# Expert stage: every low half on GpSimd, four units of lead instead of three, inserted steps moved

## What was changed

GpSimd makes the low half of every unit, with one semaphore for all of them, and VectorE makes none. The first product runs four units ahead of the second. Several inserted steps get other positions; since ScalarE's positions are counted from `u - AHEAD`, they shift with the lead too. ScalarE makes the high half of unit u-2 ahead of the silu of unit u, where it made that of u-1 behind it. TensorE gets 16 products of 128x128 by 128x512 into `bankY`, which nothing reads, between the turn of the first routing weights and the first product of unit 2.

```diff
--- before.py
+++ after.py
@@ -97,13 +97,13 @@
              for c in (2 * h, 2 * h + 1)]
 UNITS = 2 * NC * E1
 HALF = 2 * E1
-AHEAD = 3
+AHEAD = 4
 HB, HH = 4, 3
 OUT_AT = [UNITS - 14, UNITS - 12, UNITS - 6]
-ROUTE_AT = [5, 6, 8, 10, 11]
-SQUARE_AT, VAR_AT, ROOT_AT, RMS_AT = 1, 2, 2, 2
-HIGH_AT, LOW_AT, LOGITS_AT, EXP_AT = 3, 4, 4, 6
-TURN_AT, MOVE_AT = (12, 14), (13, 15)
+ROUTE_AT = [5, 7, 9, 10, 11]
+SQUARE_AT, VAR_AT, ROOT_AT, RMS_AT = 1, 1, 1, 2
+HIGH_AT, LOW_AT, LOGITS_AT, EXP_AT = 3, 4, 2, 6
+TURN_AT, MOVE_AT = (11, 13), (12, 15)
 SLOTS_W = NT + 3
 TAIL_AT = 11
 
@@ -271,7 +271,7 @@
             "w_hi", "w_lo", "dchain", "pchain")}
         E = {n: sem("e_" + n) for n in (
             "xn", "xn_hi", "xn_lo", "logits", "exp_in", "exp_out", "weights_ready", "cw_turned", "cw_moved", "cw_stored",
-            "pre", "act", "hid_w", "hid_hi", "hid_lo_even", "hid_lo_odd", "y", "z")}
+            "pre", "act", "hid_w", "hid_hi", "hid_lo", "y", "z")}
         cw_spread = [[sem(f"e_cw_spread{slot}_{e}") for e in range(E1)] for slot in range(2)]
         x_final = sem("x_final")
 
@@ -313,7 +313,7 @@
         def need_low(eng, u):
 
             if u >= 0:
-                eng.wait_ge(E["hid_lo_odd" if u % 2 else "hid_lo_even"], u // 2 + 1)
+                eng.wait_ge(E["hid_lo"], u + 1)
 
         def q_bank(n):
 
@@ -528,10 +528,10 @@
             for i in range(NT):
                 spread_keys(i, i % 2)
 
-            for u in range(1, UNITS, 2):
+            for u in range(UNITS):
                 pool.wait_ge(E["hid_hi"], u + 1)
                 pool.tensor_tensor(hidh[:, u % HH, 1, :], hid[:, u % HB, :], hidh[:, u % HH, 0, :], ALU.subtract)\
-                    .then_inc(E["hid_lo_odd"], 1)
+                    .then_inc(E["hid_lo"], 1)
 
         @block.tensor
         def _(pe):
@@ -1015,6 +1015,11 @@
                            start=(e == 0 and n == 0), stop=(e == E1 - 1 and n == 5))
                 m.then_inc(E["y"], 1)
 
+            def keep_dense(n):
+
+                for i in range(n):
+                    mm(bankY[:], w1h[:, 0, 0:P], w2h[:, 0, 0:CH], start=True, stop=True)
+
             out_product(2)
             out_product(3)
             logits(0, 0)
@@ -1029,7 +1034,9 @@
             var(4, 3)
             turn_weights(0, 0)
             turn_weights(0, 1)
+            keep_dense(16)
             first_product(2)
+            first_product(3)
 
             for u in range(UNITS):
                 k, h, s = next_half(u)
@@ -1336,7 +1343,7 @@
                 need(act, E["y"], u - HH + 1)
                 A(hidh[:, u % HH, 0, :], hid[:, u % HB, :], ACT.Copy).then_inc(E["hid_hi"], 1)
 
-            for u in range(UNITS + 1):
+            for u in range(UNITS + 2):
                 k, h, s = next_half(u - AHEAD) if u < UNITS else (0, 0, -1)
                 if s == SQUARE_AT and k == 1:
                     square(5, 2 * h)
@@ -1355,10 +1362,10 @@
                 if u - AHEAD - 1 in OUT_AT:
                     rows_out(OUT_AT.index(u - AHEAD - 1))
 
+                if u >= 2:
+                    hidden_high(u - 2)
                 if 2 <= u < UNITS:
                     silu(u)
-                if u >= 1:
-                    hidden_high(u - 1)
             rows_out(NC - 1)
 
         def add_ffn(dve, V, c):
@@ -1788,11 +1795,6 @@
                                 cbw[u // E1 % 2][:, u % E1, :].unsqueeze(1).broadcast_to([P, 2, CH]), ALU.mult)\
                     .then_inc(E["hid_w"], 1)
 
-            def hidden_low(u):
-                dve.wait_ge(E["hid_hi"], u + 1)
-                V.tensor_tensor(hidh[:, u % HH, 1, :], hid[:, u % HB, :], hidh[:, u % HH, 0, :], ALU.subtract)\
-                    .then_inc(E["hid_lo_even"], 1)
-
             weigh_hidden(0)
             weigh_hidden(1)
             for u in range(UNITS):
@@ -1811,8 +1813,6 @@
                 if u in OUT_AT:
                     final(OUT_AT.index(u))
 
-                if u % 2 == 0:
-                    hidden_low(u)
                 if u + 2 < UNITS:
                     weigh_hidden(u + 2)
             add_mixed(2 * NC - 1)
```

## The computation

```python
for _ in range(2):                                   # LOOPS
    x = rmsnorm(z, norm_w).reshape(T, D)             # T = 2048, D = 128
    combine = combine_weights(x, w_macro, w_micro)   # two softmaxes, top 2 of 4 groups, top 1 of 2
    h = silu(einsum('td,efd->tef', x, w1))           # 8 experts, F = 256
    y = einsum('tef,edf->ted', h, w2)
    z = z + einsum('ted,te->td', y, combine)
```

## The kernel as it stood

| | |
|---|---|
| median of 3 runs | 689.97 us (689.48 to 693.58) |
| profiled execution, time | 692.22 us |
| its span | 690.5 us |
| PE (TensorE) busy | 610.3 us, 88% |
| ACT (ScalarE) busy | 452.6 us, 66% |
| DVE (VectorE) busy | 444.4 us, 64% |
| POOL (GpSimd) busy | 330.0 us, 48% |
| mean granted TensorE clock | 0.970 |

### Its profile

How to read it: one execution, slowest core, us unless ns; L and a number is a source line. 1 busy time by engine, 2 the same in 40 slices (tenths; PEclk the granted TensorE clock), 3 DMA queues, 4 the chain that set the end, 5 groups by cost and what they waited for, 6 DMA issues and landing times.

```text
span 690.5 us, 11081 instructions
## 1 busy us (share of the span) xinstructions
PE 610.3 (88%) x4211; PEld 247.7 (36%) x4211; DVE 444.4 (64%) x533; ACT 452.6 (66%) x807; POOL 330.0 (48%) x341
## 2 busy tenths in 40 slices
PE   8798899999999999998976989986898988989996
PEld 6353222322222222222224435542343433434442
DVE  1676757676766767660027667756687697688764
ACT  4564657576767676767644466576686986887774
POOL 3073577678787777878820034200234244234342
PEclk9999999999999999999996999988899999999999
DMA  8224062000000000000030000000701601600701
GB/s 209 46 50 92 1 140 46 2 1 1 1 2 1 2 1 2 1 1 2 1 121 1 0 1 2 3 1 9 237 1 53 193 0 32 216 0 13 248 16 30
DMA packets 21460, 30.79 MB, mean 45 GB/s; under 512 B 4592, under 2 KB 9312, under 8 KB 21024
## 3 DMA queue, kind: packets, MB, share of 16 engines
q1 hardware_dynamic: 21408, 30.09, 15.4%
HBM read 22.55 MB, written 1.18 MB: 34 GB/s over the span
## 4 chain that ended last, share of the span: by engine, by line
PE 49%; DVE 25%; ACT 13%; issue 8%; DMA 3%; POOL 2%; POOLq 0%; ACTq 0%; DVEq 0%
DVE part_max L1483 8%; PE bank L726 7%; PE bankY L742 6%; PE stT L999 5%; PE bankM L759 4%; PE bank L1014 4%; DVE hid L1787 4%; PE stT L693 3%; PE stT L697 3%; DVE part_max L1478 2%; ACT probs L1133 2%; ACT hT L1133 2%; DMA w<-cw_rows 2%; ACT hidh L1337 2%; DVE row_max L1490 1%
## 5 line engine op out<-in xcount | busy, mean ns | idle before, releaser
L1483 DVE TENSOR_REDUCE part_max<-stT 128x4 f32<-128x2048 f32 (+2 forms) x80 | 147.7, 1863 | 72.4 <-PE stT L693 46.6
L533 POOL TENSOR_TENSOR hidh<-hid,hidh 128x1024 f16<-128x1024 f32 x32 | 72.5, 2265 | 168.2 <-ACT hidh L1337 168.2
L1133 ACT ACTIVATE probs<-bank 128x512 f32<-128x512 f32 (+2 forms) x256 | 112.6, 494 | 58.3 <-PE bank L726 56.4
L726 PE MATMUL bank<-q_st,lat 97*128 97x512 f16 (+3 forms) x384 | 104.2, 336 | 7.1 <-ACT probs L1133 2.1
L999 PE MATMUL stT<-xnh,w1h 128*128 128x512 f16 x384 | 94.7, 384 | 17.4 <-DVE hid L1787 17.3
L1014 PE MATMUL bank<-hidh,w2h 128*128 128x512 f16 x384 | 93.4, 379 | 4.6 <-DVE hidh L1793 2.5
L1337 ACT ACTIVATE hidh<-hid 128x1024 f16<-128x1024 f32 x64 | 67.1, 1049 | 21.3 <-DVE hid L1787 21.0
L1326 ACT ACTIVATE stT<-stT 128x1024 f32<-128x1024 f32 x64 | 64.5, 1009 | 24.2 <-PE stT L999 23.9
L498 POOL TENSOR_TENSOR probs<-probs 128x768 f32<-128x768 f32 (+1 forms) x32 | 67.2, 2099 | 23.2 <-PE bankY L742 23.2
L726 PEld LDWEIGHTS bank<-q_st,lat 97*128 97x128 f16 x384 | 29.2, 97 | 117.6 <-ACT probs L1133 65.6
L999 PEld LDWEIGHTS stT<-xnh,w1h 128*128 128x128 f16 x384 | 36.4, 99 | 68.9 <-DVE hid L1787 24.3
(11 more groups left out here) (288 smaller groups left out, 904.7 us busy)
## 6 DMA issues: line engine op xcount, KB each, us to landing
w<-cw_rows SPq DMA_DIRECT2D x32, 256.0 KB, 4.9
cb<-cw_rows SPq DMA_DIRECT2D x32, 256.0 KB, 5.2
q_st<-xc SPq DMA_DIRECT2D x8, 256.0 KB, 5.1
w<-in_w SPq DMA_DIRECT2D x2, 1024.0 KB, 5.8
x_rows<-in_x SPq DMA_DIRECT2D x4, 256.0 KB, 3.5
q_st<-q_hi SPq DMA_DIRECT2D x16, 64.0 KB, 2.0
q_st<-q_hi SPq DMA_DIRECT2D x8, 128.0 KB, 2.4
q_st<-sq SPq DMA_DIRECT2D x4, 256.0 KB, 5.2
```

The source lines that it names most:

```text
L533: pool.tensor_tensor(hidh[:, u % HH, 1, :], hid[:, u % HB, :], hidh[:, u % HH, 0, :], ALU.subtract)\
L726: mm(bank[e % 2][:, 0:CH - q0], lat[0:97, bq * L + kb * P:bq * L + (kb + 1) * P], q_st[0:97, GR * g + j, c * CH + q0:(c + 1) * CH], start= ...
L1133: A(probs_of(t)[:, j, 0:width], bank[e % 2][:, 0:width], ACT.Exp).then_inc(S["exp_done"], 1)
L1483: last = V.tensor_reduce(part_max[:, :, u:u + 1], heads_max[:, :, at:at + width], AX.X, ALU.max)
```

## A guess before measuring

TensorE was taken to bound the expert stage while nothing is inserted. Some 7 us from shorter VectorE queues and about 1.4 at the start, less 3.5 and some latency, were netted as 5 to 6 us less: 684.5 us, range 679 to 690.5.

## Timing with the edit

The kernel now needs 0.72% more time.

The changed kernel is slower: 695.34 us (median of 11 runs) against 691.72 us for the kernel before beside it (11 runs), a ratio of 1.0072, 95% interval 1.0046 to 1.0098. The ratio is taken over all runs; the two medians alone give 1.0052.

The account below looks back on a forecast made before the run.

Parts of the forecast that it names:

- shorter VectorE queues remove some 7: Expert stage, 500 to 640 us: taking 39 us of subtractions off VectorE removes some 7 of TensorE's 13.8 idle us.
- the latency at the start: Stage's start: GpSimd's 1 us more of latency takes back some of what the added products save.
- The danger named: Expert stage: VectorE's traffic stretches GpSimd's subtraction to 2.6 us or more, GpSimd paces the stage, about 695 us; slower by over 1%: 0.10.
- A fourth unit of lead: Expert stage: four more half-units of TensorE work before the second product, about 5 us, cover a low half 1.05 us slower.
- The spreading of routing weights stays: Expert stage: about 4 of TensorE's 13.8 idle us are left to this spreading, in its place against the first products.
- A first product at full clock saves 1.4 us, and the filling lies in the wait: Stage's start: added products fill the wait for the first routing weights; a full-clock first product saves about 1.4 us.
- 3.5 us for square, root and logits closer together: ScalarE and TensorE, two second-loop halves: square, root and earlier logits stand close together, costing 1.5 to 2 us each.
- the lead doesn't soften these waits: Expert stage: accumulators are still two, so the longer lead itself doesn't soften TensorE's waits for the weighing.

## Looking back

### Why the prediction was wrong

The forecast was 684.5 us, within 679 to 690.5; measured were 695.34 us, by the ratio over all runs 0.7% slower than before.

**Main cause.** Doubling GpSimd's work holds back VectorE's small routing operations, which stand between two weighings (VectorE's products of a unit's hidden values with its routing weights, which free TensorE's accumulators). While GpSimd subtracts without a break, a VectorE operation that reads two operands from SBUF waits for the subtraction in flight to end: 2.22 us in place of 0.29 for a comparison of 128x128, 2.01 in place of 0.18 for one of 128x32. Four operations with two SBUF operands and one small `TENSOR_SCALAR` are held, and on average lose 7.1 us in each of three halves. TensorE, with two accumulators, stops for 3.1 us behind one routing step in every half. With the routing's operands split between PSUM and SBUF, GpSimd unchanged, the same kernel took 680.84 us (ratio 0.9834), and TensorE's wait for the weighing between 500 and 640 us fell from 11.9 to 2.6 us.

**The step that failed: "shorter VectorE queues remove some 7" of TensorE's idle microseconds.** It took 39 us of subtractions off VectorE and left every other operation its old length. VectorE's busy time from 500 to 640 us did fall, from 109 to 94 us, yet TensorE's wait for the weighing rose from 10.3 to 11.9 us. The engine move alone, on the kernel before, made it 1.92% slower (703.92 us). The trace of before held the sign: the first comparison of the routing took 0.73 to 1.10 us there, and its twin 0.28 (ns, least, median and most of three):

```profile
L1716 DVE TENSOR_TENSOR gt<-pr x3: 732/1102/1102, 515.5 to 621.6; 128x128 f32<-128x128 f32 x3
L1716 DVE TENSOR_TENSOR eq<-pr x3: 278/279/279, 516.5 to 622.3; 128x128 f32<-128x128 f32 x3
```

**A cost put at nothing: the clock behind the stops.** The sum counted idle time alone. In the profile of the changed kernel TensorE's work apart from the added products takes 2.7 us longer from ScalarE's first move of routing weights to the end, and its idle time, with what those products filled, grew by 3.0 us. Behind the first and the third of the 3.1 us stops the granted clock was 0.61 and 0.62, and the next 12 products took 4.35 and 4.45 us, where 12 products behind the second stop, at full clock, took 2.76.

**The rest of the change had the wrong sign too.** Beside the engine move the sum had 1.4 us gained at the start and 3.5 us lost on square, root and logits, a loss of some 2 us. The rest of the change without the engine move, with even units' low halves left on VectorE, made the kernel 1.06% faster (683.79 us), about 7 us.

**The sum itself.** Its terms, 7 and 1.4 us gained and 3.5 lost, give 4.9 us, and less with the latency at the start; the forecast took 5 to 6. This slip is small beside the others.

**The danger named was the reverse of the real one.** The prediction feared that VectorE would stretch GpSimd's subtraction to 2.6 us, at 695 us. The time came out so by coincidence, through the opposite mechanism: the subtraction got shorter, 2149 ns after 2265. VectorE's own long subtractions, beside which it is longer, were gone; with even units back on VectorE it took 2279 ns.

**"A fourth unit of lead" covers the slower low half: right, by a smaller margin than was reckoned.** In program order one more unit of lead puts one first and one second product more between a unit's two products. At 1.29 us each that is about 2.6 us and not 5, still more than the 1.05 us to cover. TensorE's waits for low halves are 1.4 us in all, where they were 4.6.

**The spreading of routing weights stays: right.** VectorE waits 8.1 us for these transfers from 500 to 640 us, and waited 8.4.

**A first product at full clock saves 1.4 us, and the filling lies in the wait: not in every execution.** In the profile of the changed kernel the granted clock had fallen to 0.50 before the 16 products began. They took 5.98 us and ended at 483.46 us, some 1.2 us after the first weighing was done (482.2 us, when ScalarE went on from it). From the weighing's end to the end of the next first product it is 2.6 us, against 2.8 before: 0.2 us saved. In the profile of the kernel with the routing's operands in PSUM the clock stayed at 1.00, the same products were done before the weighing began, and it is 1.5 us: 1.3 us saved. How often either happens is not known.

**3.5 us for square, root and logits closer together: high.** TensorE waits 0.7 us for the squares and 1.3 us for the inputs of the logits, 2.0 us in all.

**Left open.** What share of the gain of 1.06% comes from the lead, the places, ScalarE's new order and the added products was not separated. In the kernel with the rest of the change alone the wait for the weighing is 6.7 us, where it was 17.3 before, although VectorE still makes half of the low halves. Of the 17.3, 5.3 us lay at the stage's start, where the added products now run, but the other 12.0 fell as well. The prediction remarked that the lead doesn't soften these waits; something in the rest of the change does, and which part is not known.

### What to carry to other kernels

Before work goes from VectorE to GpSimd, list the VectorE operations that stay on a critical chain and have two SBUF operands, and small `TENSOR_SCALAR`s from SBUF too, and price each at up to one GpSimd instruction; the sum of busy times doesn't show this. If GpSimd has to be busy without a break, one operand in PSUM can free such a chain, as it did here; cutting GpSimd's instruction into two pieces did not (694.16 us, ratio 1.0044). When a change bundles an engine move with new places, run the move alone: here one part lost about 13 us and the rest won about 7.

### What the runs showed of the hardware that was not expected

- A VectorE operation with two SBUF operands waits for a running GpSimd subtraction, whatever its own size: with all low halves on GpSimd, products of 32 columns took up to 2.10 us on average and subtractions of 512 columns 2.26. The routing's reductions, and its two-operand operations with one operand in PSUM, kept 0.18 to 0.30 us beside the same GpSimd work.
- A small `TENSOR_SCALAR` with one SBUF source is held as well: 128x8 took 1193 ns on average in the changed kernel, and 166 ns with GpSimd half as busy. The Trainium skill, "SBUF — State Buffer", section "Who interferes with whom", counts `tensor_scalar` among the operations that can enter a mode in which they take the ports shared with GpSimd; these numbers agree.
- Behind a stop of TensorE the granted clock can fall. After the first 3.13 us stop of the changed kernel the next six products of 128x512 took 1.79 us and the six behind them 2.56, where six take 1.29 at full clock; from 520.78 to 523.34 us the granted clock was 0.50, the lower of its two levels (1.2 GHz). After the stop near 625 us it was 1.98 and 2.47. After the one near 570 us the clock stayed at 1.00, and from 602 to 604 us it was 0.50 with no such stop before it. The chain that ended last, the kernel after:

```profile
517.71 1.24 DVE hid L1794
518.95 0.04 issue
518.99 1.79 PE stT L999 x6
520.78 2.56 PE bank L1014 x6
```

- Sixteen products put into a wait to keep TensorE going did not always run at full clock. In the profiles of the changed kernel and of the one with even units back on VectorE the granted clock had fallen to 0.50 before they began, and they took 5.98 and 5.91 us. In three others, with the subtraction in pieces, with the routing steps at their old distances and with the routing in PSUM, it was 1.00 and they took about 3.6 us.
